# Per-token attention in the second layer: one VectorE operation for four tiles in place of four

### What does this kernel compute?

```python
def _L1_attn_ref(input_seq_embs, W_Q, W_K, W_V):      # 4096 tokens of 128, HEADS = 16, HEAD_DIM = 8
    B, L, d = input_seq_embs.shape
    H, hd = (HEADS, HEAD_DIM)
    Q = (input_seq_embs @ W_Q.T).reshape(B, L, H, hd)
    K = (input_seq_embs @ W_K.T).reshape(B, L, H, hd)
    V = (input_seq_embs @ W_V.T).reshape(B, L, H, hd)
    sK = jax.nn.softmax(jnp.swapaxes(K, -1, -2), axis=-1)
    tran_V = jnp.einsum('bldh,blhe->blde', sK, V)
    out = jnp.einsum('blhd,blde->blhe', jax.nn.softmax(Q, axis=-1), tran_V)
    return out.reshape(B, L, d)
...
x = L0_attn_x                                          # 16 x 256 x 128, float32
xn = _layernorm(x, axis=-1)
x = x + _L0_attn_ref(xn, ...) + _L0_ffn_ref(xn, ...)   # state space scan; top-2 of 8 experts
xn = _layernorm(x, axis=-1)
x = x + _L1_attn_ref(xn, ...) + _L1_ffn_ref(xn, ...)   # below: per-token attention over heads; top-2 of 8 experts
return x
```

### Which lines change?

The loop over the four tiles of a group goes, in both functions. Each product of 128x1024 elements in four operations becomes one of 128x4096, and so does each sum; the tiles' dimension is folded into the access patterns. The waits between product and sum stay, once for the group. `product` was already large enough to hold four tiles in both of its halves, and nothing else moves.

```diff
--- before.py
+++ after.py
@@ -1350,15 +1350,13 @@
                 st.seq(e.tensor_reduce(ksum, k_.rearrange("p (c h) -> p c h", h=HEADS), AX_X, ALU.add))
                 e.reciprocal(qsum, qsum)
                 st.seq(e.reciprocal(ksum, ksum))
-                for t in range(TG):
-                    heads_last = product[:, 0, t, :].rearrange("p (d c h) -> p d c h", d=HD, c=HD)
-                    kt = k_[:, t * D:(t + 1) * D].rearrange("p (d h) -> p d h", d=HD).unsqueeze(2).to_broadcast(last)
-                    vt = v_of[g % 2][:, t * D:(t + 1) * D].rearrange("p (c h) -> p c h", c=HD).unsqueeze(1)\
-                        .to_broadcast(last)
-                    st.seq(e.tensor_tensor(heads_last, kt, vt, ALU.mult))
-                    st.done(e.tensor_reduce(raw[:, t * HD * HD:(t + 1) * HD * HD].rearrange("p (d c) -> p d c", c=HD),
-                                            heads_last, AX_X, ALU.add))
-                st.wait()
+                st.seq(e.tensor_tensor(product[:, 0, :, :].rearrange("p t c -> p (t c)"),
+                                       k_.rearrange("p (x h) -> p x h", h=HEADS).unsqueeze(2).to_broadcast(
+                                           [P, TG * HD, HD, HEADS]),
+                                       v_of[g % 2].rearrange("p (t c) -> p t c", c=D).unsqueeze(2).to_broadcast(
+                                           [P, TG, HD, D]), ALU.mult))
+                st.seq(e.tensor_reduce(raw, product[:, 0, :, :].rearrange("p t (x h) -> p (t x) h", h=HEADS),
+                                       AX_X, ALU.add))
                 e.tensor_tensor(t_[:, 0:TG * HD * HD].rearrange("p (t c d) -> p t d c", t=TG, d=HD),
                                 raw.rearrange("p (t d c) -> p t d c", t=TG, d=HD),
                                 ksum.rearrange("p (t d) -> p t d", t=TG).unsqueeze(3).to_broadcast(
@@ -1367,16 +1365,12 @@
 
             def head_out(g):
 
-                for t in range(TG):
-                    qt = q_of[g % 2][:, t * D:(t + 1) * D].rearrange("p (h d) -> p h d", d=HD).unsqueeze(2)\
-                        .to_broadcast(full)
-                    tt = t_[:, t * HD * HD:(t + 1) * HD * HD].rearrange("p (c d) -> p c d", d=HD)\
-                        .unsqueeze(1).to_broadcast(full)
-                    st.seq(e.tensor_tensor(product[:, 1, t, :].rearrange("p (h c d) -> p h c d", d=HD, c=HD),
-                                           qt, tt, ALU.mult))
-                    st.done(e.tensor_reduce(o_[:, t * D:(t + 1) * D],
-                                            product[:, 1, t, :].rearrange("p (c d) -> p c d", d=HD), AX_X, ALU.add))
-                st.wait()
+                st.seq(e.tensor_tensor(product[:, 1, :, :].rearrange("p t c -> p (t c)"),
+                                       q_of[g % 2].rearrange("p (x d) -> p x d", d=HD).unsqueeze(2).to_broadcast(
+                                           [P, TG * HEADS, HD, HD]),
+                                       t_[:, 0:TG * HD * HD].rearrange("p (t c) -> p t c", c=HD * HD).unsqueeze(2)
+                                       .to_broadcast([P, TG, HEADS, HD * HD]), ALU.mult))
+                st.seq(e.tensor_reduce(o_, product[:, 1, :, :].rearrange("p t (x d) -> p (t x) d", d=HD), AX_X, ALU.add))
                 o3 = o_.rearrange("p (c d) -> p c d", d=HD)
                 st.seq(e.tensor_tensor(o3, o3, qsum.unsqueeze(2).to_broadcast([P, TG * HEADS, HD]), ALU.mult))
                 e.tensor_tensor(x_all[:, group(g)], x_all[:, group(g)], o_, ALU.add).then_inc(s_att, 1)
```

### Where does the old version spend its time?

How to read it: one execution, slowest core, us unless ns; L and a number is a source line. 1 busy time by engine, 2 the same in 40 slices (tenths; PEclk the granted TensorE clock), 3 DMA queues, 4 the chain that set the end, 5 groups by cost and what they waited for, 6 DMA issues and landing times.

```text
span 881.0 us, 15832 instructions
## 1 busy us (share of the span) xinstructions
PE 646.0 (73%) x4567; PEld 441.0 (50%) x4567; DVE 683.0 (78%) x1371; ACT 423.0 (48%) x734; POOL 567.2 (64%) x554
## 2 busy tenths in 40 slices
PE   0879226589999999999999607232999888988970
PEld 0333012236666565666566307131777677767750
DVE  4788899988776766767665498987998978986936
ACT  1576542329676557667552147301444434443434
POOL 1234257679988898888888604435677767766740
PEclk9765557879999999999999855555899999998995
DMA  6511432234444444434433260300111111111109
GB/s 170 193 52 58 139 72 84 86 112 132 124 118 123 118 119 120 120 119 117 118 108 115 70 167 1 96 1 12 38 40 37 43 35 37 41 40 36 43 23 284
DMA packets 69212, 78.42 MB, mean 89 GB/s; under 512 B 10896, under 2 KB 44150, under 8 KB 69136
## 3 DMA queue, kind: packets, MB, share of 16 engines
q1 hardware_dynamic: 55696, 57.46, 22.4%
q0 software_dynamic: 9216, 17.85, 7.3%
q10 hardware_dynamic: 4224, 2.10, 0.8%
HBM read 62.43 MB, written 15.99 MB: 89 GB/s over the span
## 4 chain that ended last, share of the span: by engine, by line
PE 37%; DVE 24%; POOL 17%; issue 12%; ACT 3%; DMA 2%; SPq 2%; another core or an unknown queue 2%; POOLq 0%; DVEq 0%; ACTq 0%
POOL work L501 8%; PE po L856 6%; PE pb L811 5%; DVE work L1215 4%; PE pb L856 4%; POOL results L487 4%; PE ph L840 3%; PE ph L834 3%; POOL xrow L481 3%; PE ph L842 3%; PE ph L841 2%; PE pb L945 2%; DVE big L1300 2%; DVE pb L1207 2%
## 5 line engine op out<-in xcount | busy, mean ns | idle before, releaser
L487 POOL DMA_INDIRECT results<-res,pair_of x144 | 159.5, 1107 | 73.9 <-ACT res L639 36.6
L481 POOL DMA_INDIRECT xrow<-rows,row_of x144 | 156.1, 1084 | 41.6 <-issue 29.1
L1215 DVE TENSOR_TENSOR_SCAN work<-decay,pb 128x512 f32<-128x512 f32 x128 | 155.0, 1211 | 12.6 <-PE pb L811 10.5
L632 ACT ACTIVATE arena<-ph 128x512 f32<-128x512 f32 x144 | 86.6, 601 | 147.6 <-PE ph L842 122.2
L811 PE MATMUL pb<-work,idf 128*128 128x512 f32 x256 | 144.4, 653 | 13.0 <-POOL work L501 11.0
L856 PE MATMUL po<-w2f,arena 128*128 x864 | 126.5, 288 | 2.1 <-issue 1.9
L840 PE MATMUL ph<-xrT,w1h 128*128 128x128 f16 x576 | 116.0, 225 | 3.0 <-issue 2.7
L842 PE MATMUL ph<-xrT,w1l 128*128 128x128 f16 x576 | 115.4, 222 | 3.3 <-issue 3.3
L841 PE MATMUL ph<-xrT,w1h 128*128 128x128 f16 x576 | 114.9, 222 | 2.6 <-issue 2.3
L856 PEld LDWEIGHTS po<-w2f,arena 128*128 128x128 f32 x864 | 106.6, 193 | 6.0 <-issue 3.5
L616 ACT ACTIVATE decay<-big,avec 128x510 f32<-128x510 f32 x128 | 83.0, 710 | 47.8 <-DVE work L1215 47.6
(11 more groups left out here) (211 smaller groups left out, 1261.9 us busy)
## 6 DMA issues: line engine op xcount, KB each, us to landing
work<-c_rows SPq DMA_DIRECT2D x64, 256.0 KB
c_ring<-c_rows SPq DMA_DIRECT2D x64, 256.0 KB
decay<-in_w SPq DMA_DIRECT2D x16, 256.0 KB, 2.9
w2f<-in_w SPq DMA_DIRECT2D x8, 512.0 KB, 6.7
rows<-rows SPq DMA_DIRECT2D x16, 256.0 KB, 2.2
decay<-results SPq DMA_DIRECT2D x16, 256.0 KB, 4.1
big<-results SPq DMA_DIRECT2D x16, 256.0 KB, 4.9
xrow<-rows,row_of POOLq DMA_INDIRECT x144
```

Of the source, the lines that this page charges most:

```text
L481: e.indirect_dma_start(xrow[:, b % XR, :], None, rows_dram[l], bass.IndirectOffsetOnAxis(row_of[:, b:b + 1], 0)).then_inc(s_row[b % XR], 16)
L487: e.indirect_dma_start(res_dram[l], bass.IndirectOffsetOnAxis(pair_of[:, b:b + 1], 0), res[:, b % RR, :], None, bounds_check=NRES - 1, oob ...
L632: e.activation(hid_f[:, b % FR, :], ph[:, b % 2, :], ACT.Gelu).then_inc(s_gelu, 1)
L1215: e.tensor_tensor_scan(product_row(at), decay[:, n, :], pb[:, at % 3, :], 0.0, ALU.mult, ALU.add).then_inc(s_scan, 1)
```

### How long did it take before?

| | before |
|---|---|
| median of three executions | 882.15 us |
| the profiled execution's own time | 883.01 us |
| its span in the profile | 881.0 us |
| mean granted TensorE clock, share of full speed | 0.845 |
| VectorE busy | 683.0 us (78%) |
| TensorE matmuls busy | 646.0 us (73%) |
| GpSimd busy | 567.2 us (64%) |
| ScalarE busy | 423.0 us (48%) |
| VectorE product of 128x1024 in `head_state`, mean | 1235 ns, 32 times |
| VectorE sum of 128x1024 to 128x64, mean | 1220 ns, 32 times |
| VectorE operation on 128x512 f32 (L1381), mean | 692 ns, 8 times |

### What was predicted before the run?

The prediction took TensorE to set the second layer's pace: some 14 us of VectorE savings counted about 0 on the path, GpSimd holding cost 0 to 2 us in crowded groups, +2 us in all, giving 884 us, range 877 to 894.

### Faster or slower?

Run time went up by 2.9%.

The changed kernel takes 908.47 us, the median of ten executions (905.39 to 910.55), against 883.52 us for the kernel before. The ratio is 1.0289, with a 95% interval of 1.0265 to 1.0314: 25 us slower. The forecast was 884 us.

A forecast was written before the change was run, and what follows sets the result against it.

The forecast's parts named there:

- the change saves VectorE time, off the path: Second layer: longer operations save 0.45 us for each of four kinds in eight groups, some 14 us, about 0 on the path.
- a product holds GpSimd's indirect DMA until it ends: Second layer: an indirect DMA begun 0.18 us into a product takes 1.93 us instead of 0.97; sums don't hold it.
- about 2 x 3.7 = 7.4 us of holding a group: GpSimd, per group: two products of 4.5 us add about 7.4 us of holding, against 3.6 us before the change.
- the sum of 30.8 us of GpSimd time a group: GpSimd, per group: 18 indirect DMAs with gaps, 23.4 us, plus 7.4 us holding, against a group of 28 to 30 us.
- GpSimd's waits for ScalarE (4.4 us a group): GpSimd's waits for ScalarE's results, 30.8 us over seven groups, were claimed just to cover the extra 3.8 us a group.
- four-deep buffers the burst: Second layer: four-deep buffers were claimed to cover the burst; 0 to 2 us of loss expected in crowded groups, none in others.
- The strongest way to the other side: Second layer: VectorE's late groups hold up TensorE, 1 us a group comes back, about 874 us; faster by over 1% got 0.06.

### Why was the prediction wrong?

The main cause of the 25 us, for some 15 to 18 of them, is that GpSimd's indirect DMAs (it issues one to fetch each block's rows and one to send its results) are held by the long products, while GpSimd has little time to spare: in a group's 33 us it is busy for 24.9 us and has 18 gaps of 0.3 us. A product with two tensors from SBUF keeps an indirect DMA that begins 0.06 us or more after it waiting until it ends. With products of 4,096 columns (4.42 us), indirect DMAs of 4.07 to 5.15 us appear, and what the second layer's 144 take beyond 1.0 us each rises from 26.0 to 52.9 us; the stretch of the expert blocks grows by nearly as much, from 245.2 to 268.9 us. (That the two are so near is in part chance: with the long products kept and the sums short again, the same figure was 55.8 us, and the stretch 282.6.) With products of 1,024 columns and long sums no indirect DMA took over 2.01 us, and the loss was 1.2% in place of 2.9%. With the same 4.42 us of VectorE time, but one tensor input in place of two, no indirect DMA was held and the kernel took 886.1 us, 0.8% over the kernel before. With the long products kept and the results sent by plain DMAs of SyncE and not by GpSimd (not where the end of the kernel looks for them), it took 859.6 us, 1.7% under the kernel before.

Point by point:

- **That the change saves VectorE time, off the path, was right.** An operation of 4,096 columns takes 4.42 us against 4 x 1.22 to 1.24 for four of 1,024. VectorE's busy time fell by 10.9 us, where 14 were forecast, and bought nothing.
- **That a product holds GpSimd's indirect DMA until it ends, and that a sum doesn't, was right**, and so was the size. The forecast was about 2 x 3.7 = 7.4 us of holding a group. The trace shows 5.14 and 4.07 us in place of 1.0, so 7.2 us a group: the sum of 30.8 us of GpSimd time a group, for 18 indirect DMAs with their gaps, stood. One reading behind it was loose: the DMA of 0.97 us that was taken for a free one began 0.02 us after a further product did, and shows only that such a start isn't held.
- **The step that failed is the last one, that GpSimd's waits for ScalarE (4.4 us a group) would just cover the extra 3.8 us, and four-deep buffers the burst.** The waits made little room: against 26.9 us more of holding, GpSimd's waits for ScalarE's results between 615 and 890 us shrank by 5.8 us, from 36.6 (first line) to 30.8 (second line). They were no reserve; that they come about where TensorE's results are late, and that the holds add such places, is read from the traces and not shown by a run. Apart from the first, the changed kernel's groups take 33.2 to 33.8 us. The forecast's own sum already spoke against it: 30.8 us of GpSimd time is 1.2 us more than the 29.6 us that a group took on average, some 10 us in eight groups, and it was counted as 2. With buffers of eight results and rows fetched six blocks ahead the kernel took 906.4 us, no better: buffer depth was not what was short.

```profile
POOL results L487 <- ACT res L639: 36.6, 19, 3.9
POOL results L487 <- ACT res L639: 30.8, 15, 4.4
```

- **The loss was taken for one of GpSimd alone, and TensorE's share in it was missed.** ScalarE's waits for results that TensorE gave late sum to 93.0 us against 50.3, in pieces of up to 9.1 us, and in seven of the eight groups one begins within a microsecond after the DMA held by the group's first product is done. They go with a lower granted clock of TensorE: 0.89 from 640 to 830 us against 0.96. With the results by plain DMA they were 14.2 us, at a clock of 1.00.
- **The strongest way to the other side, that VectorE's late groups held up TensorE, had no part that shows.** VectorE's saved time brought nothing back, and after the change it idles 8.6 to 9.2 us before the sums over ScalarE's exponentials in six of the eight groups.

What stays open is how a hold reaches TensorE. In the changed kernel's trace most late results fall into GpSimd's unbroken rows of indirect DMAs (no gap over 0.85 us), 15 to 18 of them in 27 to 31 us around each pair of long products but the first. In the kernel without products, spacing them by fills removed the late results (0 us, from 69.4), but made GpSimd the bound at 3.52 us a block, and the kernel stayed slow: 1.8% over the kernel before, no better than the 1.2% without fills. Two things speak against density as the cause: the kernel before has four rows of 16 to 18 as well, and without its products, when no row has more than eleven, it has more late results and not fewer (69.4 us against 50.3). So density is not shown. Nor is the sum of the late results a measure of the loss: with long sums in place of the products it was 39.8 us, less than in the kernel before, and the time 0.8% longer. What is shown is that most of the loss needs both the long products and the results' way through GpSimd.

A second, smaller loss isn't explained either. Three arrangements with no more holding than before were slower than before: products of 1,024 columns with one long sum (1.2%), long sums in place of the products (0.8%), and short sums in place of the short products (1.2%). So about 1% of the 2.9% may belong to any change of this order of work and not to the long holds; and one product with four short sums was 1.2% slower still than the change, with nearly the same holds (55.8 us over 1.0 us each, against 52.9).

### What carries over to other kernels?

An engine that is never the bottleneck can still set the price of another's instructions: before making a two-input VectorE operation longer, look in the timeline for what GpSimd begins while one runs, and count the wait at the new length. Don't take an engine's waits in a nearly full loop as reserve: check what they wait for, since a delay may lengthen both sides of the loop. Where GpSimd issues indirect DMAs beside VectorE, try first to take transfers off it: the run that did so for the results, though not to their right places, was the only one here faster than the kernel before.

### What did the runs show of the hardware that was not expected?

- An indirect DMA is held only when it begins some time after the product. In the kernel before and in the changed one, those that began from 0.11 us before to 0.03 us after a product's start took 0.94 to 1.02 us, as if alone; every one that began 0.06 us or more after it ended 0.81 to 0.96 us after the product. A group's second product in the changed kernel lets one pass and holds the next:

```profile
721.36 4.45 DVE L1368 TENSOR_TENSOR decay<-work 128x4096 f32<-128x4096 f32 x1
...
721.35 0.97 POOL L481 DMA_INDIRECT xrow<-rows,row_of  x1 [0.30 <-issue]
722.63 4.07 POOL L487 DMA_INDIRECT results<-res,pair_of  x1 [0.30 <-issue]
```

- Four products of 1,024 columns back to back (4.63 us for all) let an indirect DMA through between them: none took over 2.01 us, where one product of 4,096 columns made 5.14.
- Removing the holds altogether didn't speed the kernel up: without any, with nearly the same VectorE time (679.9 us busy against 683.0), it took 892.1 us against 880.0.
- ScalarE can see TensorE's results some microseconds after the matmuls are shown to end. In the changed kernel the four transposes are at 717.67 us, for 0.39 us, and ScalarE gets their result at 719.83:

```profile
717.67 0.39 PE L822 MATMUL px<-idh,xrow 128*128 128x128 f16 x4
```

The ends of matmuls are modelled in the profile, so a waiting consumer's start is the safer sign of when a result was there.
